# Affine part and weighing of the wide rows moved to GpSimd in the first feed-forward of a four-layer language model

**Trace summary.** How to read it: one execution, slowest core, us unless ns; L and a number is a source line. 1 busy time by engine, 2 the same in 40 slices (tenths; PEclk the granted TensorE clock), 3 DMA queues, 4 the chain that set the end, 5 groups by cost and what they waited for, 6 DMA issues and landing times. The chain is left out here.

```text
span 1846.2 us, 24232 instructions
## 1 busy us (share of the span) xinstructions
PE 1481.5 (80%) x8555; PEld 876.1 (47%) x8568; DVE 1294.6 (70%) x2422; ACT 1032.8 (56%) x1980; POOL 215.3 (12%) x485
## 2 busy tenths in 40 slices
PE   4595557989999998697098979991899778998787
PEld 2463333435555554443084445660466444554465
DVE  5765995468988885748942356647799598774586
ACT  4474883526666666439723266641343463665796
POOL 3000000003323233000000020000000003332000
PEclk9698678979999999799599989995899897999899
DMA  5000002832323210200002000001000184620000
GB/s 106 6 1 15 1 1 102 266 105 71 87 77 83 71 38 2 97 1 0 0 1 80 0 15 1 1 1 47 1 0 1 39 197 99 92 37 2 0 18 29
DMA packets 48715, 82.66 MB, mean 45 GB/s; under 512 B 12284, under 2 KB 35580, under 8 KB 46500
## 3 DMA queue, kind: packets, MB, share of 16 engines
q1 hardware_dynamic: 27764, 58.83, 12.5%
q10 hardware_dynamic: 20064, 20.19, 3.4%
q0 software_dynamic: 768, 2.10, 0.8%
HBM read 59.56 MB, written 21.39 MB: 44 GB/s over the span
## 5 line engine op out<-in xcount | busy, mean ns | idle before, releaser
L972 ACT ACTIVATE l1a_pt<-l1a_st_ps 128x384 f32<-128x384 f32 (+1 forms) x384 | 179.1, 531 | 115.8 <-PE l1a_st_ps L877 113.9
L1046 DVE TENSOR_REDUCE l1a_top<-l1a_s_ps 128x2 f32<-128x768 f32 (+3 forms) x256 | 199.8, 820 | 37.1 <-PE l1a_s_ps L857 33.2
L821 POOL TENSOR_SCALAR_AFFINE_SELECT l1a_pt<-l1a_pt 128x256 f32<-128x256 f32 x256 | 101.2, 408 | 481.9 <-ACT l1a_pt L972 481.9
L877 PE MATMUL l1a_st_ps<-l_qs,l_ks 98*128 98x512 bf16 (+3 forms) x512 | 114.2, 304 | 11.2 <-ACT l1a_pt L972 10.6
L972 ACT ACTIVATE l3a_pt<-l3a_st_ps 128x384 f32<-128x384 f32 (+1 forms) x192 | 90.2, 536 | 59.0 <-PE l3a_st_ps L877 57.7
L851 PE MATMUL l1a_s_ps<-l_ks,l_qs 96*128 96x384 bf16 (+3 forms) x512 | 110.5, 321 | 12.2 <-PEq L218 5.1
L1046 DVE TENSOR_REDUCE l3a_top<-l3a_s_ps 128x2 f32<-128x768 f32 (+3 forms) x128 | 99.8, 821 | 26.7 <-PE l3a_s_ps L857 25.7
L892 PE MATMUL l1a_o_ps<-l1a_pt,l_v 128*32 128x512 f32 (+3 forms) x1024 | 82.3, 440 | 5.1 <-DVE l1a_o L1080 5.1
L1545 DVE CUSTOM_DVE_ANT_0 l2a_probs<-l2a_s_ps,bias_table 128x512 f32<-128x512 f32 (+3 forms) x128 | 56.1, 487 | 38.6 <-PE l2a_s_ps L1417 38.2
L851 PEld LDWEIGHTS l1a_s_ps<-l_ks,l_qs 96*128 96x128 bf16 x512 | 44.4, 102 | 54.7 <-issue 18.0
L1503 ACT ACTIVATE l2a_probs<-l2a_probs,l2a_top 128x512 f32<-128x512 f32 (+3 forms) x128 | 69.9, 550 | 0.6 <-DVE l2a_top L1545 0.6
(11 more groups left out here) (492 smaller groups left out, 3601.0 us busy)
## 6 DMA issues: line engine op xcount, KB each, us to landing
l_ks<-k SPq DMA_DIRECT2D x192, 64.0 KB, 2.3
l_qs<-q SPq DMA_DIRECT2D x192, 64.0 KB, 2.2
q<-l1p_parts ACTq DMA_DIRECT2D x16, 384.0 KB, 3.5
k<-l1p_parts ACTq DMA_DIRECT2D x16, 384.0 KB, 3.1
l_ks<-k SPq DMA_DIRECT2D x48, 128.0 KB, 4.9
l_qs<-q SPq DMA_DIRECT2D x48, 128.0 KB, 7.1
q<-l_parts ACTq DMA_DIRECT2D x8, 384.0 KB, 10.4
k<-l_parts ACTq DMA_DIRECT2D x8, 384.0 KB, 9.7
```

What stands on the lines that cost most here:

```text
L821: pool.affine_select(out=tiles, in_=tiles, compare_op=ALU.is_ge, fill=0.0, base=0, pattern=[[0, 2], [1, P]], channel_multiplier=-1).then_i ...
L877: ins = pe.matmul(st_ps[:, n % 3, lo:lo + (TPB - kb) * P], ks[0:ROWS + 2, at[0], at[1], kb * P:(kb + 1) * P], qs[0:ROWS + 2, at[0], at[1], ...
L972: act.activation(pt[:, p % NB, i % 2, lo:hi], st_ps[:, n % 3, 0:hi - lo], ACT.Exp).then_inc(exped, 1)
L1046: ins = dve.tensor_reduce(col[:, :, qb], s_ps[:, slot:slot + 2, lo:hi], AX.X, ALU.max, negate=True)
```

**Starting point.**

| what | us |
|---|---|
| median of three runs (lowest, highest) | 1852.07 (1849.68, 1852.32) |
| the profiled execution, and its span | 1848.14, 1846.2 |
| VectorE, stretch 243.30 to 256.00 (12.70): busy | 12.28 |
| ScalarE, same stretch: busy | 11.34 |
| TensorE, same stretch: busy, granted clock | 7.24, 0.76 |
| GpSimd, same stretch: busy | 0.00 |
| affine part on ScalarE, one of 128x2048 | 2.08 |
| square with row sum on ScalarE, one of 128x1024, and its read of the sum | 1.05 + 0.19 |
| VectorE: first mean (L1988) starts, last one starts | 185.19, 273.14 |
| VectorE: cut of the second pair's input (L1974) starts, its idle time before, until raise_x | 178.56, 5.95 |
| VectorE: last add of the stage starts | 283.70 |

**Reference program.**

```python
def rmsnorm(x, w):
    v = jnp.mean(jnp.square(x.astype(jnp.float32)), axis=-1, keepdims=True)
    return (x * jax.lax.rsqrt(v + EPS_NORM) * w).astype(x.dtype)

def activation_quant(x):
    scale = 127.0 / jnp.clip(jnp.max(jnp.abs(x), axis=-1, keepdims=True), EPS_Q, None)
    return jnp.clip(jnp.round(x * scale), -128, 127) / scale

def bitlinear(x, norm_w, w):          # w_q: w rounded to -1, 0, 1 times one scale
    x_norm = rmsnorm(x, norm_w)
    return jnp.einsum('bsd,hd->bsh', activation_quant(x_norm), weight_quant(w))

h = bitlinear(x, norm1_w, w1)                                # 256 -> 1024
h = act_scale * jnp.square(jax.nn.relu(h)) + act_bias
y = bitlinear(h, norm2_w, w2)                                # 1024 -> 256
```

**Change tried.** The affine part and the weighing become four GpSimd instructions per pair, on 128x1024 each; `hidden` and `weighed` get two buffers, `act_h` keeps one. VectorE's weigh becomes top_h, which only takes the maximum. ScalarE takes the mean square straight from the squares, with the affine scale and bias in the same instruction. The input part runs three turns ahead, the first product two. The arithmetic is the same.

```diff
         ms, ms_std, ms_rstd = s.sb("ms", [P, NT]), s.sb("ms_std", [P, NT]), s.sb("ms_rstd", [P, NT])
         xn, xq = s.sb("xn", [P, 2, 2, D]), s.sb("xq", [P, 2, D], BF16)
         xt = s.sb("xt", [P, 2 * KT, P], BF16)
-        hidden, act_h = s.sb("hidden", [P, 2, H]), s.sb("act_h", [P, 2, 2, H])
-        squares, weighed = s.sb("squares", [P, H]), s.sb("weighed", [P, 2, H])
+        hidden, act_h = s.sb("hidden", [P, 2, 2, H]), s.sb("act_h", [P, 2, H])
+        squares, weighed = s.sb("squares", [P, H]), s.sb("weighed", [P, 2, 2, H])
         hq, ht = s.sb("hq", [P, 2, H], BF16), s.sb("ht", [P, 2 * HT, P], BF16)
         xtop, xfac, relu_scale = s.sb("xtop", [P, 2]), s.sb("xfac", [P, 2, 2]), s.sb("relu_scale", [P, 2, 2])
         top, fac, hss, hstd, hrstd, y_scale = (s.sb("top", [P, 2]), s.sb("fac", [P, 2]), s.sb("hss", [P, 2]),
...
                         dve.wait_ge(x_turned, r)
                     dve.tensor_scalar(xq[:], xn[:, r % 2], -MAGIC, 127.0, ALU.add, ALU.min).then_inc(xq_ready, 1)
 
-                def weigh(r):
+                def top_h(r):
                     c = Chain(dve, back_chain, r * BACK)
-                    dve.wait_ge(act_ready, r + 1)
+                    dve.wait_ge(weighed_ready, 2 * r + 2)
                     if r >= 1:
                         dve.wait_ge(hq_ready, r)
-                    dve.tensor_tensor(weighed[:], act_h[:, r % 2], bcast(n2[:], 1, [P, 2, H]),
-                                      ALU.mult).then_inc(weighed_ready, 1)
-                    dve.wait_ge(weighed_ready, r + 1)
-                    c(dve.tensor_reduce(top[:], weighed[:], AX.X, ALU.max, apply_absolute_value=True))
+                    c(dve.tensor_reduce(top[:], weighed[:, r % 2], AX.X, ALU.max, apply_absolute_value=True))
 
                 def mean(r):
                     dve.wait_ge(ss_ready, 2 * r + 2)
...
                                              op0=ALU.mult, op1=ALU.mult)
                     c(dve.tensor_scalar(fac[:], fac[:], 127.0, None, ALU.mult))
                     for t in range(2):
-                        ins = dve.tensor_scalar(weighed[:, t, :], weighed[:, t, :], fac[:, t:t + 1], MAGIC, ALU.mult,
-                                                ALU.add)
+                        x = weighed[:, r % 2, t, :]
+                        ins = dve.tensor_scalar(x, x, fac[:, t:t + 1], MAGIC, ALU.mult, ALU.add)
                     c(ins)
                     if r >= 1:
                         dve.wait_ge(h_turned, r)
-                    dve.tensor_scalar(hq[:], weighed[:], -MAGIC, 127.0, ALU.add, ALU.min).then_inc(hq_ready, 1)
+                    dve.tensor_scalar(hq[:], weighed[:, r % 2], -MAGIC, 127.0, ALU.add, ALU.min).then_inc(hq_ready, 1)
 
                 def add(r):
                     dve.wait_ge(y_done, r + 1)
...
                     for t in range(2):
                         collect(dve, stats, h, 2 * r + t)
 
-                for r in range(-2, PAIRS + 1):
+                for r in range(-3, PAIRS + 1):
                     if 0 <= r < PAIRS:
-                        weigh(r)
+                        top_h(r)
                         mean(r)
-                    if r + 2 < PAIRS:
-                        front(r + 2)
+                    if r + 3 < PAIRS:
+                        front(r + 3)
                     if 0 <= r < PAIRS:
                         cut_h(r)
                     if r >= 1:
                         add(r - 1)
-                    if r + 2 < PAIRS:
-                        cut_x(r + 2)
+                    if r + 3 < PAIRS:
+                        cut_x(r + 3)
                     if r >= 1:
                         statistics(r - 1)
+
+            @block.gpsimd
+            def _(pool):
+                pool.wait_ge(ready, 48)
+                for r in range(PAIRS):
+                    pool.wait_ge(sq_ready, r + 1)
+                    for t in range(2):
+                        if r >= 1:
+                            pool.wait_ge(weighed_ready, 2 * r + t - 1)
+                        pool.tensor_scalar(act_h[:, t, :], hidden[:, r % 2, t, :], affine[:, 0:1], affine[:, 1:2],
+                                           ALU.mult, ALU.add).then_inc(act_ready, 1)
+                    if r >= 2:
+                        pool.wait_ge(hq_ready, r - 1)
+                    for t in range(2):
+                        pool.wait_ge(act_ready, 2 * r + t + 1)
+                        pool.tensor_tensor(weighed[:, r % 2, t, :], act_h[:, t, :], n2[:], ALU.mult).then_inc(
+                            weighed_ready, 1)
 
             @block.scalar
             def _(act):
...
                     act.activation(xt[:].rearrange("p k t -> p (k t)"), x_ps[:, 0:2 * KT * P], ACT.Copy).then_inc(xt_ready, 1)
 
                 def activate(r):
+                    if r >= 2:
+                        act.wait_ge(act_ready, 2 * r - 2)
+                        act.wait_ge(ss_ready, 2 * r - 2)
                     for t in range(2):
                         act.wait_ge(f_done, 2 * r + t + 1)
-                        act.activation(hidden[:, t, :], f_ps[:, t, :], ACT.Relu,
+                        act.activation(hidden[:, r % 2, t, :], f_ps[:, t, :], ACT.Relu,
                                        scale=relu_scale[:, r % 2, t:t + 1]).then_inc(relu_ready, 1)
                     act.wait_ge(relu_ready, 2 * r + 2)
-                    act.activation(hidden[:], hidden[:], ACT.Square).then_inc(sq_ready, 1)
-
-                def affine_part(r):
+                    act.activation(hidden[:, r % 2], hidden[:, r % 2], ACT.Square).then_inc(sq_ready, 1)
+
+                def mean_square(r):
                     act.wait_ge(sq_ready, r + 1)
-                    if r >= 2:
-                        act.wait_ge(weighed_ready, r - 1)
-                    act.activation(act_h[:, r % 2], hidden[:], ACT.Identity, bias=affine[:, 1:2],
-                                   scale=affine[:, 0:1]).then_inc(act_ready, 1)
-
-                def mean_square(r):
-                    act.wait_ge(act_ready, r + 1)
                     if r >= 1:
-                        act.wait_ge(mean_ready, r)
+                        act.wait_ge(std_ready, r)
                     for t in range(2):
                         if r + t >= 1:
                             act.wait_ge(ss_ready, 2 * r + t)
-                        act.activation(squares[:], act_h[:, r % 2, t, :], ACT.Square,
-                                       accum_out=hss[:, t:t + 1]).then_inc(ss_ready, 1)
+                        act.activation(squares[:], hidden[:, r % 2, t, :], ACT.Square, bias=affine[:, 1:2],
+                                       scale=affine[:, 0:1], accum_out=hss[:, t:t + 1]).then_inc(ss_ready, 1)
 
                 def root(r):
                     act.wait_ge(mean_ready, r + 1)
...
                         act.wait_ge(y_done, r)
                     act.activation(ht[:].rearrange("p k t -> p (k t)"), h_ps[:], ACT.Copy).then_inc(ht_ready, 1)
 
-                for r in range(-2, PAIRS + 1):
-                    if 0 <= r + 1 < PAIRS:
-                        turn_x(r + 1)
+                for r in range(-3, PAIRS + 1):
+                    if 0 <= r + 2 < PAIRS:
+                        turn_x(r + 2)
                     if 0 <= r < PAIRS:
                         mean_square(r)
                     if 0 <= r - 1 < PAIRS:
                         turn_h(r - 1)
                     if 0 <= r < PAIRS:
                         root(r)
-                    if 0 <= r + 1 < PAIRS:
-                        activate(r + 1)
-                    if r + 2 < PAIRS:
-                        raise_x(r + 2)
-                    if 0 <= r + 1 < PAIRS:
-                        affine_part(r + 1)
+                    if 0 <= r + 2 < PAIRS:
+                        activate(r + 2)
+                    if r + 3 < PAIRS:
+                        raise_x(r + 3)
 
             @block.tensor
             def _(pe):
...
                                             stop=(k == HT - 1))
                     ins.then_inc(y_done, 1)
 
-                for r in range(-2, PAIRS + 1):
-                    if 0 <= r + 1 < PAIRS:
-                        up(r + 1)
+                for r in range(-3, PAIRS + 1):
+                    if 0 <= r + 2 < PAIRS:
+                        up(r + 2)
                     if 0 <= r - 1 < PAIRS:
                         down(r - 1)
                     if 0 <= r < PAIRS:
                         turn_h(r)
-                    if r + 2 < PAIRS:
-                        turn_x(r + 2)
+                    if r + 3 < PAIRS:
+                        turn_x(r + 3)
 
 
 HALF_GRID = 192.0
```

**Predicted.** The prediction took VectorE to bound the kernel where the change acts, busy 12.28 of 12.7 us. 12 - 6 = 6 us saved, less a 2 us allowance, gave 1848 us, range 1841 to 1855.

**Outcome.** About level: a run takes 0.39% more time than it did.

The kernel takes 1858.91 us after the change (median of 6 runs, 1853.74 to 1860.82) against 1851.89 us before (6 runs): a ratio of 1.0039, 95% interval 1.0025 to 1.0054. It is slower, by 0.39%. The profiled execution took 1860.33 us, with a span of 1858.6 us.

What follows compares the result with a forecast made beforehand.

Steps and rivals of the forecast that it cites:

- 12 us saved between the first mean and the last: Stage's turns: shorter full turns and fewer turns with an input part bring first mean to last from 88 to 76 us.
- a deeper filling: Stage start: a third input part, with its wait for ScalarE, precedes the first maximum; first mean about 6 us later.
- an allowance of 2 us for VectorE and GpSimd disturbing each other: Stage: 2 us taken off the saving for the two engines disturbing each other's SBUF access, which no row showed.
- VectorE bounds the stage: Before the change: VectorE is busy 12.28 us of a 12.7 us stretch; a full turn is 12.89 us.
- a ring: Rounding to squares' end through TensorE and ScalarE, 2.4 + 2.8 us, then mean to next rounding's end, 6.57: 11.8 us.
- five times 1.1 us and twice 2 to 3 us: About 1.1 us less in each of five full turns; two more turns, losing their input part, shorten by 2 to 3 us.
- the 6 us that the prediction had saved before its allowance: Whole kernel: 12 us gained in the turns minus 6 us for the deeper filling.
- GpSimd's work fits into a turn: GpSimd's four 128x1024 instructions cost at most 4 x 2.9 = 11.4 us, mostly a whole turn ahead of use.
- The way to the slower side: GpSimd's products run far slower, or slow VectorE over 1.5 us a turn; GpSimd becomes the ring; slower had chance 0.17.

**Why the prediction was wrong.**

The prediction was 1848 us, as the sum of 12 us saved between the first mean and the last, 6 us lost in a deeper filling, and an allowance of 2 us for VectorE and GpSimd disturbing each other; measured were 1858.91 us, 0.39% over the kernel before.

**The main cause: while GpSimd's affine and product instructions run, VectorE's rounding and even its mean, an instruction on 128x2 numbers, are held up, most often until the GpSimd instruction beside them ends, and that costs about 10 us.** Shown by two kernels: with the affine part and the weighing left out and no work on GpSimd the changed kernel took 1848.14 us; with GpSimd running the same kinds of instructions on tiles that nobody reads it took 1858.09 us. What else differs between them, a filling of GpSimd's own tile at the start, accounts for at most 0.9 us. The change itself, at 1858.91 us, has the second one's time. In its trace means of 0.17 us take 1.84 and 1.93 us and end within 0.03 us of GpSimd's products. That it is the ports of SBUF at which the two meet is not shown by these runs, which only show who stood beside whom. The Trainium skill, page "SBUF — State Buffer", section "Who interferes with whom", says that VectorE and GpSimd share one pair of SBUF ports, that it is an exclusive lock and not a split of bandwidth, that of VectorE's instructions those in a two-port mode or with two SBUF inputs need it, and that whoever comes second blocks fully. The trace agrees: 0.17 us became 1.84 us.

Point by point:

- That VectorE bounds the stage, and that a ring (rounding, TensorE's turning, ScalarE's two sums of squares, mean, next rounding) takes its place at about 11.8 us a turn: right. Without GpSimd's work the turns alternate between 11.7 and 12.25 us (202.57 to 214.24, 214.24 to 226.49), 12.0 on average. The squares took 1.24 instead of 1.05 us each, which the ring did not include: 0.4 us a turn. The Trainium skill, page "ScalarE: Activation LUTs", section "What ACT_TABLE_LOAD costs", gives about 93 ns for each operand that is a pointer to one number per partition; scale and bias are two such, which makes an estimate of 0.19 us. The trace agrees: 1.236 - 1.053 = 0.18.
- That the time from the first mean to the last falls from 88 to 76 us: a little too much. The prediction's own terms, five times 1.1 us and twice 2 to 3 us, give 9.5 to 11.5 us and not 12; without GpSimd's work it fell by 10.2 us, to 77.7. In the change itself it was 87.3 us (191.19 to 278.53). This is where the gain went.
- That the deeper filling costs about 6 us: too little. Counted from the stage's first instruction, the first mean starts 7.2 us later without GpSimd's work and 8.2 us later in the change. That 191.19 less 185.19 is 6.0 is chance: the execution profiled before entered the stage 2.2 us later. The kernel before with the deeper order alone took 1857.36 us, about 6 us more: the order is a loss by itself, and only pays where it frees or hides something. It does hide GpSimd: with the order undone the change took 1870.46 us, and VectorE's maximum waited 36.7 us for the products.
- So the 6 us that the prediction had saved before its allowance were 3.05 us: 1848.14 us without GpSimd's work, against 1851.19 for the kernel before, measured in the same set of runs.
- That GpSimd's work fits into a turn: right. It is busy some 8 us of 13, and nothing in the stage waits for its data.
- **The step that failed is the allowance of 2 us for disturbance: it measured 10 us.** That is 8 of the 11 us by which the forecast was off; the other 3 are the net saving just told. No row of before showed the two engines on SBUF together in such instructions, and the sum gave the unknown a small number. It should have been priced by what may stand behind what: GpSimd runs for some 8 us of every turn, and VectorE's mean and rounding beside it lost 0.78 + 0.27 = 1.05 us a turn on average, 8.4 us in eight turns, and one other small instruction 1.8 us. That is as much as the prediction had saved. The way to the slower side that it named, turns of 13.5 us and about 1857 us, came in its first half: the five turns from the first mean on took 13.5 us on average, 12.0 without GpSimd's work, because GpSimd slowed VectorE. GpSimd did not become the ring, as that sentence had it, since VectorE's maximum never waited for its products.

Put together, in the stage, from its first instruction to its last add: the deeper order alone +6.2 us; taking the weighing off VectorE and the affine part off ScalarE -8.3 us; GpSimd's running +9.7 us; in sum the 7.6 us by which the stage grew. The whole kernels' medians give the same three steps within 1.1 us.

**What to carry to other kernels.**

Work moved from VectorE to GpSimd was not moved off VectorE's path here, since VectorE's instructions that fell into GpSimd's running time stood still: price such a move by them, each up to the rest of what GpSimd has in hand, and count only those on the path. This wait stood in no list of waits; look for a tiny instruction that has grown and compare its end with the other engine's. Price a deeper pipeline by itself: with eight turns, one more turn of filling cost 6 us here before it had hidden anything. And measure a stage from its own first instruction, since two executions can enter it some 2 us apart.

**What the runs showed that was not expected.**

- Cutting GpSimd's instructions finer made it worse: VectorE's mean did not get in between two quarters of a product that followed each other at once, but stood up to 5.13 us, to the end of a row of eight, and the kernel went from 1858.9 to 1876.1 us. With a wait between the quarters the longest mean was 0.39 us and the kernel took 1866.7 us. The Trainium skill, in the section named above, lets the first comer have the ports for its whole instruction; here it had them for a whole row of instructions, and the measurement decides.
- Not every row held VectorE so. In the change a mean got in between the two whole products of a pair: it ended at 269.19, about where the first of the two did (266.81 and half of 4.66), and the second ran on to 271.47. In the kernel with quarters a mean beside a row of eight affine quarters stood for 0.56 us and ended 0.5 us before the row did. Why the quarters of a product held it and these did not is open. The lines of the change, then of the kernel with quarters:

```profile
266.81 4.66 POOL L2045 TENSOR_TENSOR f_weighed<-f_act_h,f_n 128x1024 f32<-128x1024 f32 x2
267.90 1.29 DVE L1985 TENSOR_SCALAR f_hss<-f_hss 128x2 f32<-128x2 f32 x1
...
278.63 4.31 POOL L2041 TENSOR_SCALAR f_act_h<-f_hidden,f_affine 128x256 f32<-128x256 f32 x8 [4.32 <-ACT f_hidden L2081]
281.87 0.56 DVE L1985 TENSOR_SCALAR f_hss<-f_hss 128x2 f32<-128x2 f32 x1
```

- The disturbance goes both ways. A pair's two affine instructions on GpSimd took 2.38 us beside VectorE's statistics and maximum (in the last turn that has them), and 3.88 us beside its scaling and rounding.
- VectorE's maximum over 128x2048 took 2.27 us beside GpSimd's products, and 2.29 us before: not every instruction of VectorE waits.
- A held instruction cost next to nothing off the path. While the stage fills, two of VectorE's input steps took 3.63 and 2.71 us beside GpSimd's first pair, instead of 0.73 and 0.69. Without GpSimd's work VectorE waited 6.04 us for ScalarE right behind them, in the change only 1.16 us, and the first mean came only 1.0 us later after the stage's first instruction.
